# Cross-attention maxima, the exp table and two score blocks moved ahead of the last FF products

## What was changed

`early2(i)` holds for the steps 3 to 7. Ahead of such a step, four of the eight cross-maxima groups are formed in the banks of the first FF product (4 and 5) at the end of the step before, and two blocks of self scores stand ahead of the last two `ff2`, where one stood. The two fillers there and the two in the attention part are left out. The exp table is loaded behind the last gelu and ahead of the last `ff_hi`. The other four maxima groups, the value products, the turn of the context and the QKV products stand at other places of the attention part.

```diff
@@ -213,12 +213,31 @@
 
         MAX2_AT_1 = {3: (0, 1), 4: (2, 3), 5: (4, 5), 6: (6, 7)}
 
+        EARLY2, EARLY2_REST, EARLY2_BANKS = 4, {1: (4,), 2: (5,), 3: (6, 7)}, (0, 0, 1, 0, 1, 0, 1, 0)
+        QK_SELF_EARLY, QK_CROSS_EARLY = {3: 0, 5: 1, 6: 2, 8: 3}, {1: 4}
+
+        def early2(i):
+
+            return 2 < i < B
+
         def max2_at(i):
-            return MAX2_AT_1 if i == 1 else MAX2_AT
+            return EARLY2_REST if early2(i) else MAX2_AT_1 if i == 1 else MAX2_AT
+
+        def mt2_at(i):
+            return 4 if early2(i) else MT2_AT
+
+        def row2_at(i):
+            return 5 if early2(i) else MT2_AT
+
+        def values_at(i):
+            return (4, 5, 7, 9) if early2(i) else (3, 5, 7, 9)
+
+        def max2_banks(i, u):
+            return [ps_ff1[EARLY2_BANKS[u]]] * 2 if early2(i) else ps_f2
 
         def ctx_at(i):
 
-            return 1 if i > 2 else 3
+            return 4 if early2(i) else 1 if i > 2 else 3
 
         MAX_AT = {"v": (0,), "oproj": (1,), 3: (2,), 4: (3,), "q2": (4,), 5: (5, 6), 6: (7, 8), 7: (9,)}
 
@@ -240,7 +259,9 @@
         TAIL_FIRST, TAIL_REC, TAIL_PROJ = 4, 7, 9
         TAIL_BESIDE = {0: 4, 2: 5}
 
-        def qk_at(on):
+        def qk_at(on, i):
+            if early2(i):
+                return QK_SELF_EARLY, QK_CROSS_EARLY
             return (QK_SELF, QK_CROSS) if CROSS in on else (QK_FIRST, {})
 
         def units_of(on):
@@ -906,7 +927,7 @@
 
                 on, tab = streams_of(i), ring(streams_of(i), before_of(i))
                 for T in range(NT):
-                    if T == MT2_AT and CROSS in on:
+                    if T == row2_at(i) and CROSS in on:
                         max_row(1, i - 1, ps_f2[1])
                     if SELF in on and T:
                         exps1(T, i, tab["st", T][0])
@@ -999,6 +1020,8 @@
                 for m in range(2, NM):
                     if FFN in on:
                         gelu(m, i - 2)
+                    if m == NM - 1 and early2(i + 1):
+                        load_table(ACT.Exp, exp_table, i + 1)
                     if m == MT_AT and QKV in on:
                         max_row(0, i + 1, flat[tab["mt", 0][0]])
                     if FFN in on:
@@ -1012,7 +1035,8 @@
                     if m == TR2_AT and QKV not in on and CROSS in on:
                         tr_hi_part(2, i - 1, flat[tab["late", 2][0]])
                 if QKV in on:
-                    load_table(ACT.Exp, exp_table, i + 1)
+                    if not early2(i + 1):
+                        load_table(ACT.Exp, exp_table, i + 1)
                     exps1(0, i + 1, tab["st", 0][0])
 
             def tail_step(i):
@@ -1164,7 +1188,7 @@
 
 
                 if m == 0:
-                    if CROSS in on:
+                    if CROSS in on and not early2(e - 1):
                         pe.wait_ge(max2_red.sem, max2_red.at(e - 2))
                     pe.wait_ge(tr_lo[0].sem, tr_lo[0].at(e))
 
@@ -1222,8 +1246,11 @@
 
 
                 (T0, nt), h = MAX2_PAIRS[u // 2], u % 2
+                early = early2(e + 1)
                 if u == 0:
-                    if not tail(on):
+                    if early:
+                        pe.wait_ge(ffp_done.sem, ffp_done.at(e - 2, NM - 1))
+                    elif not tail(on):
                         pe.wait_ge(out_ready.sem, out_ready.at(e - 2))
                         if SELF in on:
                             pe.wait_ge(qk_lo.sem, qk_lo.at(e + 1))
@@ -1232,7 +1259,11 @@
                         pe.wait_ge(v_copied.sem, v_copied.at(1))
                     pe.wait_ge(q2_spread.sem, q2_spread.at(e))
                     pe.wait_ge(k2_spread.sem, k2_spread.at(e))
-                if u >= 2:
+                if early and u == 1:
+                    pe.wait_ge(max2_red.sem, max2_red.at(e, 1))
+                if early and u == 2:
+                    pe.wait_ge(ffp_done.sem, ffp_done.at(e - 2))
+                if u >= 2 + early:
                     pe.wait_ge(max2_red.sem, max2_red.at(e, u - 1))
                 for T in range(T0, T0 + nt):
                     for q in range(KT):
@@ -1281,6 +1312,8 @@
                     pe.wait_ge(freed.sem, freed.at(i + step_offset, count))
 
                 pe.wait_ge(ffp_done.sem, ffp_done.at(i - 3))
+                if early2(i):
+                    pe.wait_ge(max2_red.sem, max2_red.at(i - 1))
                 if QKV in on:
                     pe.wait_ge(tr_lo[0].sem, tr_lo[0].at(i + 1))
                 return ps_pv[b]
@@ -1409,23 +1442,25 @@
                 on, tab = streams_of(i), ring(streams_of(i), before_of(i))
                 bank_of = pv_ring(streams_of(i), before_of(i))
                 for T in range(NT):
-                    if SELF in on and T:
+                    if SELF in on and T > early2(i):
                         scores1(T, i, take(tab, ("st", T), i))
                     if CROSS in on:
-                        if T in FILL_MAX2 and FFN in before_of(i) and SELF in on:
+                        if T in FILL_MAX2 and FFN in before_of(i) and SELF in on and not early2(i):
                             unread(FILL_MAX2[T], take_pv(0, 0, i, on, bank_of))
                         for u in max2_at(i).get(T, ()):
-                            maxima2(u, i - 1, on, ps_f2)
+                            maxima2(u, i - 1, on, max2_banks(i, u))
                     if i == 0 and T == 2:
                         bias_w1_columns()
-                    if T == MT2_AT and CROSS in on:
+                    if T == mt2_at(i) and CROSS in on:
+                        pe.wait_ge(out_ready.sem, out_ready.at(i - 3))
                         max_turn(1, i - 1, ps_f2[1])
-                    if T in qk_at(on)[0] and QKV in on:
-                        qk(qk_at(on)[0][T], i + 1, on)
+                    if T in qk_at(on, i)[0] and QKV in on:
+                        qk(qk_at(on, i)[0][T], i + 1, on)
                     if SELF in on and T == ctx_at(i):
                         ctx_turn(i, take_pv(0, 1, i, on, bank_of))
-                    if SELF in on and T % 2 and T > 1:
-                        values1(T // 2 - 1, i, take_pv(0, T // 2 - 1, i, on, bank_of))
+                    if SELF in on and T in values_at(i):
+                        g = values_at(i).index(T)
+                        values1(g, i, take_pv(0, g, i, on, bank_of))
                 if SELF in on and CROSS not in on:
                     values1(NG - 1, i, take_pv(0, NG - 1, i, on, bank_of))
                     return
@@ -1434,8 +1469,8 @@
                         scores2(g, i - 1, take(tab, ("st2", g), i))
                     if g == 0 and SELF in on:
                         values1(NG - 1, i, take_pv(0, NG - 1, i, on, bank_of))
-                    if g in qk_at(on)[1] and QKV in on:
-                        qk(qk_at(on)[1][g], i + 1, on)
+                    if g in qk_at(on, i)[1] and QKV in on:
+                        qk(qk_at(on, i)[1][g], i + 1, on)
                     if g == TR3_AT and FFN in on and SELF in on:
                         transposes(2, i - 2, flat[take(tab, ("tr", 2), i)])
                     if g >= 1 and CROSS in on:
@@ -1575,6 +1610,8 @@
                 def tile(m):
                     if FFN in on:
                         ff1(m, i - 2, bank_of)
+                    if early2(i + 1) and m == NM - 1:
+                        maxima2(0, i, on, max2_banks(i + 1, 0))
                     if FFN in on and m > 1:
                         ff2(m - 2, i - 2, on)
 
@@ -1621,6 +1658,16 @@
                         transposes(0, i + 2, flat[take(tab, ("tr", 0), i)])
                     if m == TR2_AT and QKV not in on and CROSS in on:
                         transposes(2, i - 1, flat[take(tab, ("late", 2), i)])
+                if early2(i + 1):
+                    following = ring(streams_of(i + 1), on)
+                    maxima2(1, i, on, max2_banks(i + 1, 1))
+                    scores1(0, i + 1, take(tab, ("st", 0), i))
+                    ff2(NM - 2, i - 2, on)
+                    maxima2(2, i, on, max2_banks(i + 1, 2))
+                    scores1(1, i + 1, take(following, ("st", 1), i + 1))
+                    maxima2(3, i, on, max2_banks(i + 1, 3))
+                    ff2(NM - 1, i - 2, on)
+                    return
                 if FFN in on:
                     ff2(NM - 2, i - 2, on)
                 if QKV in on:
@@ -2067,15 +2114,16 @@
                         phase_c(T)
                     if CROSS in on:
                         for u in max2_at(i).get(T, ()):
-                            reduce2(u, i - 1, ps_f2)
+                            reduce2(u, i - 1, max2_banks(i, u))
                     if QKV in on and CROSS in on and T == 1 and i <= 2:
                         tr_lo_part(0, i + 1, ps_t0)
-                    if T in qk_at(on)[0] and QKV in on:
-                        qk_parts(qk_at(on)[0][T], i + 1)
+                    if T in qk_at(on, i)[0] and QKV in on:
```

(15 more changed lines are left out.)

## What the kernel has to compute

```python
h1 = ln(x);  x = attn(h1, h1, q1, k1, v1, o1_w, o1_b) + x        # self-attention, 256 keys
h2 = ln(x);  x = attn(h2, context, q2, k2, v2, o2_w, o2_b) + x   # cross-attention, 77 keys
h3 = ln(x);  a, g = split(h3 @ ff_w1 + ff_b1)                    # 320 -> 2 * 1280
out = (a * gelu(g)) @ ff_w2 + ff_b2 + x                          # 1280 -> 320
# attn: softmax(q k^T / 4) v per head, then the output projection
```

## The kernel as it stood

| | |
|---|---|
| three timed runs | 689.65, 693.21, 754.1 us (median 693.21) |
| the profiled execution | 690.96 us, span 689.4 us |
| PE busy | 599.2 us (87%) |
| DVE busy | 451.1 us (65%) |
| ACT busy | 316.3 us (46%) |
| POOL busy | 182.8 us (27%) |

### Its profile

How to read it: one execution, slowest core, us unless ns; L and a number is a source line. 1 busy time by engine, 2 the same in 40 slices (tenths; PEclk the granted TensorE clock), 3 DMA queues, 4 the chain that set the end, 5 groups by cost and what they waited for, 6 DMA issues and landing times.

```text
span 689.4 us, 17479 instructions; the slowest of 8 cores (684.8 to 689.4 us)
## 1 busy us (share of the span) xinstructions
PE 599.2 (87%) x5964; PEld 423.2 (61%) x5964; DVE 451.1 (65%) x969; ACT 316.3 (46%) x473; POOL 182.8 (27%) x188
## 2 busy tenths in 40 slices
PE   4857976777699999999999999999999989887987
PEld 4724533344457775677567756776678648764876
DVE  3898767468767767777777767785687566332421
ACT  0335454464564347523752376237633772425232
POOL 5054045004322123122313231322141123231332
PEclk9956877596999999999999999999999999998999
DMA  8950130041113010501041114110321020101000
GB/s 241 332 160 7 47 69 23 29 98 56 54 30 89 20 54 30 108 22 53 23 106 30 30 46 98 39 29 27 87 50 29 26 54 7 30 21 26 1 20 20
DMA packets 36901, 40.02 MB, mean 58 GB/s; under 512 B 10584, under 2 KB 31616, under 8 KB 36432
## 3 DMA queue, kind: packets, MB, share of 16 engines
q1 hardware_dynamic: 34800, 29.73, 16.7%
q10 hardware_dynamic: 2016, 9.18, 4.1%
HBM read 16.50 MB, written 2.62 MB: 28 GB/s over the span
## 4 chain that ended last, share of the span: by engine, by line
PE 65%; DVE 18%; issue 8%; ACT 4%; DMA 2%; POOL 1%; DVEq 1%; SPq 0%; ACTq 0%; POOLq 0%
PE ps L1151 36%; PE ps L1399 9%; PE ps L1298 5%; DVE m_q L1992 4%; PE ps L1310 3%; PE ps L1216 3%; PE ps L1144 3%; PE ps L1259 2%; PE ps L1270 2%; ACT probs L867 2%; DMA x_in<-in_x 1%; DVE o_c L2024 1%; DVE m_q L2001 1%; DVE xhat L1905 1%; PE ps L1240 1%
## 5 line engine op out<-in xcount | busy, mean ns | idle before, releaser
L1151 PE MATMUL ps<-ah,w 128*128 128x256 f16 x960 | 155.9, 276 | 4.1 <-DVE ah L1917 2.3
L623 POOL TENSOR_TENSOR ff_l<-ff_g,ff_h 128x256 fp32r<-128x256 f32 x80 | 58.7, 734 | 257.2 <-ACT ff_h L903 257.0
L1151 PEld LDWEIGHTS ps<-ah,w 128*128 128x128 f16 x960 | 94.8, 99 | 25.1 <-issue 12.3
L867 ACT ACTIVATE probs<-ps,sc 128x1024 f32<-128x1024 f32 x80 | 85.6, 1109 | 43.2 <-PE ps L1259 43.2
L1992 DVE TENSOR_REDUCE m_q<-ps 128x4 f32<-128x1024 f32 x80 | 95.7, 1217 | 13.0 <-PE ps L1216 12.0
L1151 PE MATMUL ps<-al,w 128*128 128x256 f16 x320 | 88.3, 276 | 0.0
L893 ACT ACTIVATE ff_g<-ps,cvec,sc 128x256 f32<-128x256 f32 x80 | 45.0, 563 | 88.8 <-PE ps L1151 84.8
L2043 DVE SCALAR_TENSOR_TENSOR ff_g<-ps,cvec,ff_g 128x256 f32<-128x256 f32 x80 | 38.6, 482 | 70.6 <-ACT ff_g L893 66.9
L903 ACT ACTIVATE ff_h<-ff_g 128x256 fp32r<-128x256 f32 x80 | 33.3, 416 | 93.8 <-DVE ff_g L2043 91.7
L1399 PE MATMUL ps<-w_h,ff_h 128*128 128x320 f32 x160 | 55.7, 348 | 5.6 <-POOL ff_l L623 5.6
L876 ACT ACTIVATE probs<-ps,sc 77x1024 f32<-77x1024 f32 x40 | 44.4, 1109 | 21.3 <-PE ps L1270 21.1
(11 more groups left out here) (198 smaller groups left out, 1240.4 us busy)
## 6 DMA issues: line engine op xcount, KB each, us to landing
w<-in_w ACTq DMA_DIRECT2D x3, 1152.0 KB, 21.2
o_c<-o_raw SPq DMA_DIRECT2D x16, 192.0 KB, 3.6
x_in<-in_x SPq DMA_DIRECT2D x8, 320.0 KB, 3.1
xb<-in_x SPq DMA_DIRECT2D x8, 320.0 KB, 3.0
out<-late SPq DMA_DIRECT2D x8, 320.0 KB, 2.2
q<-qk_h SPq DMA_DIRECT2D x16, 128.0 KB, 2.7
k<-qk_h SPq DMA_DIRECT2D x16, 128.0 KB, 2.1
o_c<-o_raw SPq DMA_DIRECT2D x16, 128.0 KB, 3.6
```

Source lines behind the costliest of these rows:

```text
L623: nc.gpsimd.tensor_tensor(ff_l[:, m % 2], ff_g[:, m % 2], ff_h[:, m % 2].bitcast(f32), ALU.subtract).then_inc(ffl_done.sem, 1)
L867: nc.scalar.activation(probs[:, T % NP, :], flat[s][:, :], ACT.Exp, scale=sc[:, E1:E1 + 1]).then_inc(exp_done[0].sem, 1)
L1151: last = mm(dst, lhs, rhs, start=(n == 0), stop=(n == len(pairs) - 1))
```

## Expected

It took each of five affected steps to begin with a serial stretch, TensorE being nearly full only later. Terms 2.0 + 0.5 + 1.0 - 1.5 gave 2.0 us per step, 10 us off about 692: 682 us, range 673 to 691.

## Timing with the edit

Change in run time: +1.1%.

The changed kernel takes 699.38 us (median of 13 runs) where the kernel before takes 690.03 us: it is slower, with a ratio of 1.0109 (95% interval 1.009 to 1.0128). The ratio is of the fast runs alone, without the one slow run of each kernel (754.1 us before, 722.13 us after); the two medians lie 1.4% apart. The forecast was 682 us.

What follows compares the result with a forecast made beforehand.

Steps and rivals of the forecast that it cites:

- Four filler groups: Beside the last FF products and among the next step's cross maxima: leaving them out was to gain 2.0 us per step.
- The table behind the gelu, and a smaller gap before the fifth exp: Start of a step's attention: earlier exp table to gain 0.5 us, less ScalarE idling before the fifth exp 1.0 us.
- I take 1.5 us back: Deduction per step: last FF product and output about 1 us later, and first values product behind block four.
- the sum: All terms per affected step, 2.0 + 0.5 + 1.0 - 1.5: a gain of 2.0 us.
- In the later, full part of the attention part only removed TensorE work shows: After the fifth exp's wait: TensorE nearly full, 10.49 of 10.70 us, so only removing its work gains time.
- The strongest way to the other side: Reduction waits ahead of the last product and ScalarE stalls lose 3.5 us against 2.0: 1.5 us more per step, about 700.

## Looking back

### Why the prediction was wrong

The forecast was 682 us, 10 us faster. The kernel became slower: 699.38 us against 690.03 in the medians, and a ratio of 1.0109 (1.009 to 1.0128).

**The main cause is TensorE's clock.** The new order, without the fillers, makes two gaps per step in which TensorE is idle for a third to well over half of some 2.5 us, and behind about half of them the granted clock falls to 0.5 for 3.4 us, which makes a step 1.5 us longer. On the slowest core it was busy for 0.86 of 2.20 us while the last reductions of the cross maxima ran on VectorE, and the next 3.60 us had a clock of 0.54. Between 200 and 570 us there were 39 such drops on the eight cores, against one before; the lost clock time rose by 8.3 us per core and the mean span by 6.5 us. Eight useless products per step, put into the first gap and nothing else, brought the ratio from 1.0109 to 1.0013. With query-key products moved back to the second gap, and no fillers, it was 1.0008, and with both edits 0.9985 (0.9972 to 0.9998), with no drop up to 550 us. The two do not add up: each alone takes most of the loss away. Filling the first gap also cuts the drops behind the second, from 21 to 12. The clock records fit that: in the changed kernel 13 of the 18 first-gap drops were followed by one behind the second gap of the same step, and of the 22 steps without a first-gap drop only 8 had one. What links the two was not tried.

Point by point:

- *"Four filler groups, about 0.5 us each on the path, so 2.0 us per step."* This is the step that failed, and with it the sign. The chain of waits showed them with 0.45 and 0.54 us because TensorE was running them while the next thing was not ready. The kernel before with only the fillers left out has undisturbed steps of 71.01 us against 71.26, a gain of 0.25 us, and others between 0.3 us shorter and 0.1 us longer, and is slower as a whole, 696.24 us (ratio 1.0054), since its clock drops 21 times. The forecast priced their time and not what they hold up. The granted clock was 1.00 in every stretch that I had read, and I took that for a property of the kernel and not for the work of the fillers.
- *The table behind the gelu, and a smaller gap before the fifth exp: 1.5 us.* This term failed too. The first exp does come 0.9 us earlier after the last gelu, but the third one 0.12 us later, as its scores stand behind more work on TensorE, the last FF product among it. With a full clock (core 7) ScalarE waits 0.91 us before the third exp and 1.05 us before the fifth; before it was one wait of 2.10 us. The fifth exp starts 0.9 us earlier after the gelu (8.81 against 9.73 us), and by the first cross group that has turned into 0.25 us later. From the gelu table to the exp table a step takes 43.4 us where it took 44.6, and from there to the next gelu table 27.5 where it took 26.3: what the table gained is given back.
- *"I take 1.5 us back"* because the last FF product and the output come later. The mechanism was right: on the slowest core the FF output runs at 256.28 us and four reductions queue behind it on VectorE. As a size the whole step is what can be compared: without a drop it gains 0 to 0.4 us, where the sum said 2.0.
- *In the later, full part of the attention part only removed TensorE work shows.* This missed that the change also moves query-key products out of it. They had filled a wait fixed by other engines: transposes, high half on ScalarE, low half on VectorE, then the pair of banks for the last score group. That wait, 0.74 us in the changed kernel, was 0.66 us with fillers in the first gap and 0.65 us with the layer norm issued earlier besides (692.75 us); the earlier norm alone gained nothing (699.25 us). It became the second gap. With one product back among the cross scores and one moved next to the wait, the step was 0.3 us shorter and the drops behind the second gap ended.
- *The strongest way to the other side* had TensorE waiting for one reduction after another and a time of 700 us, close to what came. That the number is close is luck. The waits are there (0.86 and 0.32 us), but they alone make no step longer: the changed kernel's steps without a drop take no more than before. The loss that I had priced as waiting was the clock behind the waiting. The range given ended at 691 us, and so left no room for a small loss.

### What to carry to other kernels

A filler product in a tuned kernel may be what keeps the clock up, and not slack: before one is removed, look for the wait that it stands in, and ask whether TensorE stays busy there without it. When work is moved forward, look at the place that it leaves: if what stands there is bound by other engines, as the last cross scores were here, the move opens a gap and shortens nothing. Read the granted clock of every step and of every core, in stretches of one or two microseconds, since a slice of 17 us shows such drops hardly at all.

### What the runs showed of the hardware

- The clock fell behind gaps well short of full idleness: TensorE was busy for 0.86 of 2.20 us, with a granted clock of 1.00 before, and the clock was 0.50 from some 0.3 us after the end of it until 3.4 us later; it also fell behind a stretch with 1.67 of 2.60 us busy. Behind two stretches with 1.59 and 1.83 of 2.20 us busy it did not fall. The same gap, 0.91 of 2.20 us on another core, was not followed by a drop. So cores of one run have from 3 to 7 drops each, which is part of why their spans differ by up to 10.3 us (688.1 to 698.4).
- One drop costs 1.5 us of the step (72.13 against 70.67 us), and a step with two, the second reaching past its end, lasts about 2.3 us longer (73.19 against 70.93).
- Two VectorE scalings of 128 x 320 from SBUF to SBUF took 0.79 us together by themselves and 2.43 us while GpSimd ran its bias additions of 1.5 to 1.6 us each. The Trainium skill, "GPSIMD Engine Reference", section "Specifications", says that GpSimd shares its SBUF interfaces with VectorE and contends with VectorE instructions that run in a 2-port mode or have two SBUF inputs; the trace agrees in that the scalings that took longer are those that overlap, and no run here shows the mode that they ran in. Here it cost next to nothing: with the layer norm moved so that they ran clear of each other the kernel took 699.25 us, as the chain behind it was held by ScalarE.
